# Transformer layer on one core: the diagonal of the key maxima on ScalarE

## The edit

The instruction that writes the diagonal moves from VectorE's list (a multiplication by a scalar per partition, between `keys_max` and `squares_sum`) to ScalarE's list (a copy with a scale per partition, between `tokens1` and `values`). Its inputs, its output and the semaphore that it raises stay.

```diff
 # ScalarE
+            def keys_diagonal(g):
+                act.wait_ge(kmax_ready, g + 1)
+                nc.scalar.activation(kdiag[:], ident[0:E, 0:E], ACT.Copy, scale=kmax[:, g % 2:g % 2 + 1])\
+                    .then_inc(kdiag_ready, 1)
...
                 at_block(squares1, s + 2)
                 at_block(tokens1, s + 1)
+                at_block(keys_diagonal, s)
                 at_block(values, s)
                 at_block(keys_max_copy, s)
 # VectorE
-            def keys_diagonal(g):
-                dve.wait_ge(kmax_ready, g + 1)
-                nc.vector.tensor_scalar(kdiag[:], ident[0:E, 0:E], kmax[:, g % 2:g % 2 + 1], None, ALU.mult)\
-                    .then_inc(kdiag_ready, 1)
...
                 at_block(attended, s - 2)
                 keys_max(s)
-                keys_diagonal(s)
                 at_block(squares_sum, s + 2)
```

## The computation

```python
h = patches @ tok_W.T + tok_b + pos                     # (8, 1024, 64)
n = layernorm(h)
q, k, v = to_heads(n @ Wq.T + bq), to_heads(n @ Wk.T + bk), to_heads(n @ Wv.T + bv)   # (1, 8, 1024, 64)
q = softmax(q, axis=-1) * sqrt(64)
k = softmax(k, axis=-2)   # over the 1024 positions
h = h + from_heads(q @ (k^T v))
h = h + sum over the 2 chosen of 8 experts of (gelu(layernorm(h) @ W1 + b1) @ W2 + b2)
```

## Where the time went without the edit

| | |
|---|---|
| time, median of 3 runs | 262.9 us (262.9 to 264.84) |
| profiled execution, its own time | 263.23 us |
| its span | 261.4 us |
| mean granted TensorE clock | 0.997 |
| busy: TensorE matmul | 244.6 us (94%) |
| busy: VectorE | 178.5 us (68%) |
| busy: ScalarE | 143.7 us (55%) |
| busy: GpSimd | 82.9 us (32%) |
| chain that ended last, TensorE's share | 85% |

### Its profile

How to read it: one execution, slowest core, us unless ns; L and a number is a source line. 1 busy time by engine, 2 the same in 40 slices (tenths; PEclk the granted TensorE clock), 3 DMA queues, 4 the chain that set the end, 5 groups by cost and what they waited for, 6 DMA issues and landing times.

```text
span 261.4 us, 5013 instructions
## 1 busy us (share of the span) xinstructions
PE 244.6 (94%) x1562; PEld 156.8 (60%) x1562; DVE 178.5 (68%) x537; ACT 143.7 (55%) x265; POOL 82.9 (32%) x98
## 2 busy tenths in 40 slices
PE   6969699999999778999999999999999999999993
PEld 6858699999998764544544545545444454454440
DVE  1578589999977678677677677677677676665222
ACT  1322056677677335765765755755755746745640
POOL 8214477777735233303303303303303303300000
PEclk9999999999999999999999999999999999999998
DMA  7993124500000000000000000000000000000101
GB/s 148 232 195 132 72 81 144 222 4 0 3 0 3 0 3 3 0 5 18 20 0 20 20 0 20 20 0 20 20 0 20 20 0 20 21 0 20 24 0 40
DMA packets 18959, 10.25 MB, mean 39 GB/s; under 512 B 11950, under 2 KB 17710, under 8 KB 18816
## 3 DMA queue, kind: packets, MB, share of 16 engines
q1 hardware_dynamic: 16704, 8.88, 13.8%
q10 hardware_dynamic: 2112, 1.05, 2.0%
q0 software_dynamic: 128, 0.13, 0.2%
HBM read 5.86 MB, written 4.19 MB: 38 GB/s over the span
## 4 chain that ended last, share of the span: by engine, by line
PE 85%; DVE 5%; DMA 4%; POOL 2%; ACT 2%; issue 1%; ACTq 1%; DVEq 0%; POOLq 0%
PE ps L999 24%; PE ps L991 13%; PE ps L992 11%; PE ps L874 8%; DMA x_sb<-in_x_dram 4%; PE ps L1011 4%; PE ps L924 3%; PE ps L976 3%; PE ps L938 3%; PE ps L870 2%; PE ps L969 2%; PE ps L855 2%; PE ps L1005 1%; PE ps L864 1%; PE ps L912 1%
## 5 line engine op out<-in xcount | busy, mean ns | idle before, releaser
L504 ACT ACTIVATE hid<-ps 128x1024 f32<-128x1024 f32 x64 | 65.6, 1024 | 47.7 <-PE ps L992 46.3
L999 PE MATMUL ps<-hid,w_sb 128*64 128x512 f32 x256 | 69.0, 618 | 0.1
L991 PE MATMUL ps<-xhl,w_hh 128*128 128x512 f32 x128 | 56.4, 440 | 1.3 <-ACT xm L494 1.3
L992 PE MATMUL ps<-xm,w_aug 82*128 82x512 f32 x128 | 50.5, 395 | 0.0
L366 POOL TENSOR_TENSOR rstd<-var,minus_half 128x4 f32<-128x4 f32 x16 | 16.1, 1008 | 107.7 <-DVE var L725 103.3
L991 PEld LDWEIGHTS ps<-xhl,w_hh 128*128 128x128 f32 x128 | 24.3, 190 | 19.0 <-ACT hid L504 13.0
L999 PEld LDWEIGHTS ps<-hid,w_sb 128*64 128x64 f32 x256 | 12.7, 134 | 23.7 <-issue 22.7
L992 PEld LDWEIGHTS ps<-xm,w_aug 82*128 82x128 f32 x128 | 24.5, 191 | 2.8
L874 PE MATMUL ps<-w_bd,x_pt 128*128 128x128 f32 x192 | 25.3, 275 | 0.0
L874 PEld LDWEIGHTS ps<-w_bd,x_pt 128*128 128x128 f32 x192 | 24.6, 192 | 0.7
L494 ACT ACTIVATE xm<-ps 18x128 fp32r<-18x128 f32 x64 | 17.1, 268 | 12.5 <-PE ps L982 12.0
(11 more groups left out here) (112 smaller groups left out, 390.5 us busy)
## 6 DMA issues: line engine op xcount, KB each, us to landing
residual_by_patch<-h_sb SPq DMA_DIRECT2D x8, 256.0 KB, 2.0
h<-residual_by_patch SPq DMA_DIRECT2D x1, 2048.0 KB, 7.9
out_dram<-xc SPq DMA_DIRECT2D x16, 128.0 KB, 2.0
x_sb<-in_x_dram ACTq DMA_DIRECT2D x4, 256.0 KB, 7.1
x_sb<-in_x_dram SPq DMA_DIRECT2D x4, 256.0 KB, 8.4
w_raw<-in_L_ffn_W_dram SPq DMA_DIRECT2D x2, 256.0 KB
posb<-in_L_tok_pos_embed_dram SPq DMA_DIRECT2D x1, 256.0 KB, 10.2
aug_raw<-in_L_ffn_W_dram SPq DMA_DIRECT2D x1, 256.0 KB
```

The costliest lines, as they stand in the source:

```text
L504: nc.scalar.activation(hid[:, pair % 2], ps[:, at:at + 2, :], ACT.Gelu).then_inc(hid_ready, 1)
L991: nc.tensor.matmul(ps[:, bank, :], w1_hh[:, e, :], xhl[p][:], start=True, stop=False)
L992: mm = nc.tensor.matmul(ps[:, bank, :], w_aug[:, e * HID:(e + 1) * HID], xm[p][:], start=False, stop=True)
L999: mm = nc.tensor.matmul(ps[k * E:(k + 1) * E, B_DOWN, :], w2_sb[:, 2 * pair + k, :], hid[:, pair % 2, k, :], start=False, stop=(pair == 3) ...
```

## On the chip

Run time went up by 1.5%.

| | before | after |
|---|---|---|
| time, median of 4 runs | 263.01 us (262.90 to 264.84) | 267.71 us (265.85 to 267.98) |
| ratio of the means | | 1.0147, 95% interval 1.0083 to 1.0211 |
| profiled execution, its span | 261.4 us | 266.2 us |
| mean granted TensorE clock in it | 0.997 | 0.985 |
| busy: VectorE, ScalarE | 178.5, 143.7 us | 177.4, 145.7 us |

What follows compares the result with a forecast made beforehand. Attention was taken as VectorE, ScalarE and TensorE locked in steps of about 6.8 us, the expert stage as held by TensorE. Adding 4 x 0.32 + 2 x 0.15 = 1.6 us gave 264.5 us, range 263.2 to 265.8.

Steps and rivals of the forecast that it cites:

- VectorE gains nothing from the 0.25 us that it gives up: Attention steps: VectorE gives 0.25 us per step to ScalarE but gains nothing, waiting for ScalarE's squares after the diagonal anyway.
- The steps with squares cost 1.6 us in all: Six attention steps where ScalarE also does squares: four lose 0.32 us each, the first two 0.15 us each, 1.6 us.
- The late diagonal: Attention steps: spreading matmul starts 0.41 us late, TensorE waits, key-maximum copy slips to 69.31 from 68.99, round 0.32 us longer.
- The instruction's length: ScalarE's diagonal in attention: 0.31 us, taken from the nearest row, a 64x64 copy with a scale per partition.
- The last two steps cost nothing: Last two attention steps: no cost; in step 6 the diagonal is done near 75.05, before the spreading matmul's 75.22.
- A sum of the steps alone: Whole kernel: 4 x 0.32 + 2 x 0.15 = 1.6 us from attention; nothing behind gives it back, as TensorE holds the expert stage.
- The strongest way to over 1% slower: Attention: whole 0.41 us plus 0.1 us handing over in all six steps, 3.1 us, 266.0 us; over 1% slower given 0.17.

## Afterwards

### Why the prediction had the direction and the cost of the steps, and missed the time

The main cause: of the 4.7 us that the kernel lost, about 1.4 us are the change's own cost, and the larger part, about 3.3 us, is TensorE's clock, which fell to 1.2 GHz twice in most runs of the changed kernel and, by their times, in most of the first runs of the old one not at all. In the profiled executions the two places behind which it fell hold 1.66 and 1.62 us of the difference of 4.8 us. With TensorE's gaps at the two entries filled with dummy transposes, the changed kernel took 264.6 to 264.7 us at full clock and the old one 263.24 us.

- **VectorE gains nothing from the 0.25 us that it gives up.** Right. In each of the six steps with squares it waits 0.43 or 0.44 us for them after the change, instead of 0.15 or 0.16 us.
- **The steps with squares cost 1.6 us in all.** The size was near: 1.43 us between the traces, and 1.39 us between the filled kernels. That is partly luck, since the path behind it was wrong, as the next point says. Four steps at 0.32 us and two at 0.15 us were forecast; five grew by 0.20 to 0.23 us each and one by 0.38 us.
- **The late diagonal makes TensorE wait, delays the key-maximum copy by 0.32 us, and so lengthens the round.** The first half came: TensorE stood idle for 0.24 us, and the copy came 0.35 us later in its step (0.08 us of the forecast were handing over, for which no row was given; it took 0.05 and 0.03 us). But the round doesn't go through that copy. In step 0 the copy came 0.13 us later and in step 4 0.35 us, and each of these steps grew by 0.20 to 0.23 us. Among the kernels with filled gaps, at full clock, the changed one took 264.63 us. With the diagonal one place earlier on ScalarE, TensorE's wait was gone and the time was 264.65 us. With the diagonal back on VectorE, and an instruction of the same form on ScalarE whose output nobody reads, it was 264.63 us. What lengthens a step is that ScalarE starts the values' copy 0.23 us later after VectorE's query subtraction (2.49 instead of 2.26 us). From there the traces show the round go on through GpSimd: its bias addition waits for the values, and some 4.6 us after they start its multiplication ends, within 0.1 us of VectorE's next query subtraction, in every step before the last with squares and in every kernel of the study. The late diagonal counts once: from step 5 to 6 the step grew by 0.38 us, and with the diagonal earlier by 0.23 us (6.19 against 5.96 us).
- **The instruction's length.** 0.31 us was taken from a copy with a scale per partition; it took 0.34 us, but the next instruction began 0.23 us after it. The Trainium skill, page "ScalarE: Activation LUTs", section "What ACT_TABLE_LOAD costs", gives 186 ns and 0.833 ns an element, about 93 ns more for a pointer operand, and an overlap of about 93 ns back to back. By that page an estimate for 64 elements is 332 ns, and 239 ns to the next start; the trace agrees with 336 and about 235 ns.
- **The last two steps cost nothing.** Right: in step 6 the spreading matmul didn't wait, and the step from 6 to 7 stayed at 6.7 us.
- **A sum of the steps alone, 4 x 0.32 + 2 x 0.15 us.** This is the step that failed: it puts everything outside the steps at nothing, TensorE's clock with it, and gives no reason. In its place the runs showed two falls of the clock, 1.66 and 1.62 us in the profiled execution. All its rows come from one profiled execution of the old kernel, with a mean clock of 0.997. The rows of before that warned of it were there: TensorE idle for 2.13 us ahead of step 0, a stretch at the entry to the expert stage with gaps of 0.51, 1.14 and 0.35 us, and one of three runs at 264.84 us, 1.94 us above the others. In 42 more runs the old kernel took some 263.31, 264.88 or 266.33 us at mean clocks near 0.998, 0.992 and 0.984: there a fall costs about 1.5 us. A range of 263.2 to 265.8 us had room for the change or for falls, not for the change and two falls.
- **The strongest way to over 1% slower** was a round that takes the whole wait and a handover in six steps, 266.0 us. It didn't come; the time went over 1% by the clock.

Why the same rows end once at full clock and once at half isn't in the traces. The first fall in the trace of the changed kernel comes before the changed instruction runs, with TensorE's rows up to there equal to those of before within 0.05 us. The Trainium skill, page "TensorE: Matmul & The Clock Gate", section "What's actually happening", says that the activity window of the gate is free-running and isn't reset when a kernel starts; that the same kernel shows none, one or two falls agrees with it. By that rule the place of a sparse stretch decides, too. The changed attention moves the second stretch by 1.4 us against the first. That this is why the changed kernel had two falls in eight of ten runs, and the old one in 3 of 42 (11 of all 50, by a mean clock of 0.984 or less), is argued and not shown: no run moved a stretch without the change's work.

### What to carry to other kernels

Ask of a round which engine's run it goes through, and where it leaves that run: an instruction moved ahead of that place costs what it occupies there (here 0.23 us, of which 0.20 to 0.23 us showed in a step), whether or not anyone waits for its output, and the engine that gives it up may only wait longer. A delay behind that place, as that of the key-maximum copy here, can cost nothing. And one profile is one draw of TensorE's clock: where it has gaps, as at the two entries here, look at several runs' times and clocks, price the fall (here 1.5 to 1.7 us each), and compare kernels at the same clock or with the gaps filled.

### What the runs showed of the hardware

- In some executions the clock fell behind short gaps: behind one of 2.13 us, behind 3 us in which no gap was over 1.14 us, and behind one gap of 1.28 us with TensorE busy on both sides. Each time it went from 1.00 to 0.50 and back. In the profiled execution of the kernel before it stayed at 1.00 behind the same gaps.
- Dummy transposes in fp32 held it: with 44 more of them, in all three gaps, none of twelve runs fell below a mean of 0.995, where the same kernel without these had none of ten above 0.991.
- VectorE's mean of 8 values per partition took 0.16 us with GpSimd idle, and 0.63 to 0.89 us beside GpSimd's multiplication of 128x512, ending 0.02 to 0.04 us after it in 40 steps of eight traces.
